# Second expert layer: tokens sorted without gaps, masked passes by tile and expert, norm in sorted order

**Profile.** The page is one execution under the profiler, slowest core; times in us unless marked ns, Lnnn a source line. Parts: engine busy times, 40 slices in busy tenths (PEclk is TensorE's granted clock), DMA queues, the critical chain, the costliest instruction groups (busy, mean ns, idle before and its releaser), DMA issues. The chain is left out here.

```text
span 859.0 us, 20505 instructions
## 1 busy us (share of the span) xinstructions
PE 715.8 (83%) x8024; PEld 359.3 (42%) x8024; DVE 658.8 (77%) x1317; ACT 526.6 (61%) x1028; POOL 238.3 (28%) x295
## 2 busy tenths in 40 slices
PE   5999978887736999963989999999999999946880
PEld 2333236553426999961412222222222222236770
DVE  7887985446875555537799999999999999664555
ACT  3763622365713444425629999999999999624453
POOL 0130010204216767552473300100000100006773
PEclk9999989997856999985958999999999999767995
DMA  3440010000082311221756650403300000032123
GB/s 101 98 100 3 1 24 5 4 3 1 0 302 95 110 48 50 38 61 60 205 129 148 170 126 2 88 16 75 73 16 2 2 2 9 4 128 84 50 50 101
DMA packets 40968, 55.47 MB, mean 65 GB/s; under 512 B 9210, under 2 KB 31234, under 8 KB 40490
## 3 DMA queue, kind: packets, MB, share of 16 engines
q1 hardware_dynamic: 36906, 46.04, 20.1%
q0 software_dynamic: 3968, 8.13, 3.5%
HBM read 35.22 MB, written 14.55 MB: 58 GB/s over the span
## 5 line engine op out<-in xcount | busy, mean ns | idle before, releaser
L1063 DVE TENSOR_REDUCE arena<-psum 128x1 f32<-128x1024 f32 x256 | 292.8, 1217 | 10.4 <-PE psum L932 10.4
L1201 ACT ACTIVATE arena<-psum 128x512 f32<-128x512 f32 x512 | 276.5, 597 | 18.7 <-PE psum L961 11.4
L932 PE MATMUL psum<-arena 56*128 56x512 bf16 x512 | 164.5, 404 | 4.7 <-DVE arena L1063 3.6
L974 PE MATMUL psum<-arena 128*32 128x256 f32 (+1 forms) x1944 | 163.4, 408 | 5.9 <-issue 5.9
L961 PE MATMUL psum<-arena 59*128 59x512 bf16 x512 | 158.4, 390 | 0.1
L369 PE MATMUL psum<-arena 128*128 128x128 f32 x808 | 108.1, 281 | 0.4 <-DVE arena L420 0.4
L369 PEld LDWEIGHTS psum<-arena 128*128 128x128 f32 x808 | 102.0, 198 | 0.7 <-DVE arena L420 0.7
L974 PEld LDWEIGHTS psum<-arena 128*32 128x32 f32 x1944 | 38.8, 108 | 107.5 <-issue 61.6
L932 PEld LDWEIGHTS psum<-arena 56*128 56x128 bf16 x512 | 28.9, 95 | 115.6 <-DVE arena L1063 97.9
L485 POOL DMA_INDIRECT rows_y<-arena x62 | 62.6, 1009 | 37.7 <-DVE arena L434 31.9
L396 PE MATMUL psum<-arena 128*128 (+1 forms) x496 | 66.5, 277 | 2.8 <-ACT arena L464 2.0
(11 more groups left out here) (314 smaller groups left out, 1059.5 us busy)
## 6 DMA issues: line engine op xcount, KB each, us to landing
arena<-scr_q SPq DMA_DIRECT2D x32, 224.0 KB
arena<-scr_k SPq DMA_DIRECT2D x15, 448.0 KB
arena<-in_f_up SPq DMA_DIRECT2D x1, 4096.0 KB, 14.0
arena<-rows_y SPq DMA_DIRECT2D x12, 256.0 KB, 4.8
scr_q<-arena SPq DMA_DIRECT2D x6, 384.0 KB, 5.3
arena<-in_f_down SPq DMA_DIRECT2D x1, 2048.0 KB, 17.0
arena<-in_f_up SPq DMA_DIRECT2D x1, 2048.0 KB, 9.4
rows_x<-xn SPq DMA_DIRECT2D x5, 256.0 KB, 13.0
```

The lines of the kernel that those rows point to most:

```text
L932: mm = pe.matmul(ps[:, bank + half, :], q[rows, k, qh, h, qt * P:(qt + 1) * P], kk[rows, k, h, half * BLK:(half + 1) * BLK], start=True, s ...
L974: mm = pe.matmul(ps[32 * h:32 * h + 32, 7, at], va[:, kb, (st % NG) * HG + h, :], pt[:, (u % 3) * HG + h, at], start=kb == 0 and half != 1 ...
L1063: dve.tensor_reduce(mx[:, qh, h * 4 + qt:h * 4 + qt + 1], ps[:, bank:bank + 2, :].rearrange("p a b -> p (a b)"), X, ALU.max).then_inc(S("a ...
L1201: act.activation(pt[:, (u % 3) * HG + h, :], ps[:, bank_of(i), :], ACT.Exp, scale=float(HD) ** -0.5).then_inc(S("a1_exp"), 1)
```

**Starting point.**

- time, median of three runs: 855.79 us
- the profiled execution: its own time: 860.77 us
- the profiled execution: span of the core: 859.0 us
- busy in the span: TensorE (PE): 715.8 us (83%)
- VectorE (DVE): 658.8 us (77%)
- ScalarE (ACT): 526.6 us (61%)
- GpSimd (POOL): 238.3 us (28%)
- granted TensorE clock, mean of the span: 0.903
- granted clock, 780 to 790, 790 to 830, 840 to 859 us: 0.80, 1.00, 0.50

**Computes.**

```python
B, S, H = hidden_states.shape          # 2048 tokens of H = 128, already normalised; E = 8 experts
x = hidden_states.reshape(-1, H)
router_logits = x @ Wr.T
expert_idx = jnp.argmax(jax.nn.softmax(router_logits, axis=-1), axis=-1)
inter = jnp.zeros((x.shape[0], W1.shape[2]), dtype=x.dtype)      # 512 wide
for e in range(E):
    mask = (expert_idx == e)[:, None].astype(x.dtype)
    inter = inter + mask * jax.nn.gelu(x @ W1[e] + b1[e], approximate=False)
y = inter @ Wo + bo + x                # Wo is shared by the experts
mu = jnp.mean(y, axis=-1, keepdims=True)
var = jnp.mean(jnp.square(y - mu), axis=-1, keepdims=True)
out = (y - mu) * jax.lax.rsqrt(var + LN_EPS) * gamma + beta
...
x = x + _L1_ffn_ref(_layernorm(x, axis=-1), ...)   # the kernel's output
```

**Modification.**

- The list sorted by expert has no gaps: 16 tiles of 128 tokens. A tile may hold tokens of several experts, so each pair of tile and expert that occurs is one pass, at most 23; the program always makes 23. A pass computes the whole tile with one expert's matrix and adds its result into the tile through a 0/1 mask per token.
- A row in DRAM (`pairs`) is now 1 KB: the normalised token and the residual plus beta, which GpSimd adds up in the attention stage before (three blocks) and at the start of this one (the last). 16 gathers fetch both parts. All 16 tiles stay in SBUF.
- The bias goes into the Gelu: four activations of 128x128 on ScalarE, each with a per-partition bias read from the copied matrix (516 columns now), in place of VectorE's sum and one activation of 128x512.
- The statistics, the norm and the residual are computed tile by tile in sorted order between the passes, as soon as the last pass that can touch a tile is done. The root of the first groups is a power on GpSimd with one correction step on VectorE, of the last two a square root on ScalarE.
- 16 scatters write finished rows straight to the output. The store of results to DRAM, its loads and the four stores are gone.
- The first expert layer's helpers are split off and otherwise as before.

The core of the diff:

```diff
--- before.py
+++ after.py
...
+def columns_of(top):
+    return width_of(top) if top == 2 else NT
...
+def route1_dve(c):
+    name, s, dve, own, ps, S = "f1", c.mem, c.dve, c.own_dve, c.psum, c.sem
+    choose_dve(c, name, None, 1)
+    begin, below, begun, first_tile, rank = (s[v] for v in ("begin", "below", "more", "tiles", "rank"))
+    before, count = counts_of(c)
+    dve.wait_ge(S(name + "_counted"), 1)
+    dve_step(c, dve.tensor_tensor(below[:], s["lower"][:].rearrange("p (a b) -> p a b", b=NE),
+                                  count.unsqueeze(1).broadcast_to([P, NE, NE]), ALU.mult))
+    dve_step(c, dve.tensor_reduce(begin[:], below[:], X, ALU.add))
+    dve_step(c, dve.tensor_tensor(s["row"][:], begin[:].unsqueeze(1).broadcast_to([P, NT, NE]), before, ALU.add))
+    spots_dve(c, name, 1, (s["first"][:, 0:NT, :],))
+    dve_step(c, dve.tensor_scalar(begun[:], begin[:], 0.0, None, ALU.add))
+    dve_step(c, dve.tensor_scalar(first_tile[:], begun[:], 7, None, ALU.logical_shift_right))
+    own.on(dve.scalar_tensor_tensor(rank[:], first_tile[:], float(NT - 1), s["order"][:], ALU.min, ALU.subtract))
+    dve.wait_ge(S(name + "_found"), 1)
+    dve.tensor_scalar(s["source"][:], ps[:, 5, 0:NT], -1.0, 0.0, ALU.add, ALU.max).then_inc(S(name + "_sourced"), 1)
+    after, owner, steps, tile, place = (s[v] for v in ("after", "owner", "steps", "tile", "place"))
+    dve.wait_ge(own.sem, own.n)
+    over = lambda v: v[:].unsqueeze(2).broadcast_to([P, PASSES, NE])
+    each = lambda v: v[:].unsqueeze(1).broadcast_to([P, PASSES, NE])
+    dve_step(c, dve.tensor_tensor(after[:], over(steps), each(rank), ALU.is_ge))
+    dve_step(c, dve.tensor_reduce(owner[:], after[:], X, ALU.add))
+    own.on(dve.tensor_scalar(s["expert"][:], owner[:], -1.0, None, ALU.add))
+    dve_step(c, dve.scalar_tensor_tensor(tile[:], steps[:], float(NE + 1), owner[:], ALU.add, ALU.subtract))
+    dve.tensor_copy(s["tile_no"][:], tile[:]).then_inc(S(name + "_owned"), 1)
+    dve_step(c, dve.scalar_tensor_tensor(place[:], tile[:], float(P), s["number"][:, 0:1].broadcast_to([P, PASSES]), ALU.mult, ALU.add))
+    dve_step(c, dve.tensor_tensor(after[:], over(place), each(begin), ALU.is_gt))
+    dve_step(c, dve.tensor_reduce(place[:], after[:], X, ALU.add))
+    dve_step(c, dve.tensor_tensor(s["mask"][:], place[:], owner[:], ALU.is_equal))
...
+def rows1_sp(c, part, blocks):
     at = slice(blocks[0] * TPB, (blocks[-1] + 1) * TPB)
+    to = c.pairs.rearrange("(t p) (k d) -> p t k d", p=P, d=D)[:, at, part, :]
+    c.sp.dma_start(to, c.mem[("xn", "x")[part]][:, at, :]).then_inc(c.sem("f1_rows"), 16)
...
+PASSES = NT + NE - 1
+TURN_AT = (0, 1, 2, 3, 3, 4, 5, 5, 6, 7, 8, 8, 9, 10, 10, 11)
+GROUPS = ((0, 4), (4, 8), (8, 11), (11, 13), (13, 14), (14, 15), (15, 16))
+BY_POWER = 5
+VARIANCE_AT = (12, 16, 19, 21, 22, 23, 24)
+POWER_AHEAD = {4: 1, 8: 2, 11: 3, 13: 4}
+APPLY_AT = (13, 14, 15, 16, 17, 17, 18, 18, 20, 20, 21, 22, 22, 23, 24, 24)
...
+def tile_of_pass(c, engine, p):
+    return engine.value_load(c.mem["tile_no"][0:1, bass.ds(p, 1)], min_val=0, max_val=NT - 1)
...
+def ffn1_sp(c, w):
+    for name in ("up", "down"):
+        c.sp.dma_start(c.mem["e_" + name][:], w["f1_" + name]).then_inc(c.sem("f1_weights"), 16)
+    c.weights = 32
+    c.sp.wait_ge(c.sem("out"), 16 * NT)
...
 def ffn1_dve(c, x):
...
+    m, dve, own, ps, S = c.mem, c.dve, c.own_dve, c.psum, c.sem
...
+    route1_dve(c)
+    xs, xt, bn, mv, v, r, e = (m[k] for k in ("e_x", "e_xt", "bn", "mv", "f1_v", "f1_r", "f1_e"))
+    mask, biased = m["mask"], {}
+    dve.wait_ge(c.loads.sem, c.loads.n)
+    dve.wait_ge(S("f1_owned"), 1)
+    def take(k):
+        dve.wait_ge(S("f1_turned"), k + 1)
+        dve.tensor_copy(xt[:, k, :], ps[:, (4, 6)[k % 2], 0:P]).then_inc(S("f1_copied"), 1)
+        biased[k] = own.on(dve.tensor_tensor(xs[:, k, 0:D], xs[:, k, 0:D], m["f1_bo"][:], ALU.add))
+    def gain(p):
+        tile = bass.ds(tile_of_pass(c, dve, p), 1)
+        dve.wait_ge(own.sem, biased[min(p, NT - 1)])
+        if p:
+            dve.wait_ge(S("f1_ready"), p)
+        dve.wait_ge(S("f1_down"), p + 1)
+        y = merged(xs[:, tile, 0:D])
+        dve.scalar_tensor_tensor(y, ps[:, 5 + 2 * (p % 2), 0:P], mask[:, p:p + 1], y, ALU.mult, ALU.add).then_inc(S("f1_ready"), 1)
+    def statistics(k):
+        dve.wait_ge(S("f1_ready"), k + NE)
+        dve_step(c, dve.bn_stats(bn[:, k, :], xs[:, k, 0:D]))
+        own.on(dve.bn_aggr(mv[:, k, :], bn[:, k, :]))
+    def variance(g):
+        at = slice(*GROUPS[g])
         dve.wait_ge(own.sem, own.n)
...
+        dve.tensor_scalar(v[:, at], mv[:, at, 1], 1e-12, None, ALU.add).then_inc(S("f1_var"), 1)
+    def root(g):
+        at = slice(*GROUPS[g])
+        dve.wait_ge(S("f1_root"), g + 1)
+        if g < BY_POWER:
+            dve_step(c, dve.scalar_tensor_tensor(e[:, at], v[:, at], -0.5, r[:, at], ALU.mult, ALU.mult))
+            dve_step(c, dve.tensor_tensor(e[:, at], e[:, at], r[:, at], ALU.mult))
+            dve_step(c, dve.scalar_tensor_tensor(r[:, at], e[:, at], 1.5, r[:, at], ALU.add, ALU.mult))
         else:
...
+            dve_step(c, dve.reciprocal(r[:, at], r[:, at]))
+    def apply(k):
+        y = xs[:, k, 0:D]
+        dve_step(c, dve.scalar_tensor_tensor(y, y, mv[:, k, 0:1], m["f1_gamma"][:], ALU.subtract, ALU.mult))
+        dve.scalar_tensor_tensor(y, y, r[:, k:k + 1], xs[:, k, D:2 * D], ALU.mult, ALU.add).then_inc(S("f1_done"), 1)
+    for s in range(PASSES + 2):
+        for k in range(NT):
+            if TURN_AT[k] == s:
+                take(k)
+        if s >= 2:
+            gain(s - 2)
+        for k in range(NT):
+            if APPLY_AT[k] == s and k < NT - 2:
+                for g in range(len(GROUPS)):
+                    if GROUPS[g][0] == k:
+                        root(g)
+                apply(k)
+        if NE + 1 <= s:
+            statistics(s - NE - 1)
+        for g in range(len(GROUPS)):
+            if VARIANCE_AT[g] == s:
+                variance(g)
+    for k in (NT - 2, NT - 1):
+        root(len(GROUPS) - NT + k)
+        apply(k)
 def ffn1_act(c):
...
+    m, act, ps, S = c.mem, c.act, c.psum, c.sem
+    w, h, rs = m["e_w"], m["e_h"], m["rs"]
...
+    act.wait_ge(S("f1_owned"), 1)
+    act.wait_ge(S("f1_weights"), c.weights)
+    for s in range(PASSES + 1):
+        if s < PASSES:
+            e = expert_of(c, act, s)
+            if s >= 2:
+                act.wait_ge(S("f1_up"), s - 1)
+                act.wait_ge(S("f1_acted"), s - 1)
+            act.copy(w[:, s % 2, :], merged(m["e_up"][:, bass.ds(e, 1), :])).then_inc(S("f1_picked"), 1)
+        if s >= 1:
+            k = (s - 1) % 2
+            act.wait_ge(S("f1_up"), s)
+            for f in range(FC):
+                at = slice(f * P, (f + 1) * P)
+                z = act.activation(h[:, k, at], ps[:, k, at], ACT.Gelu, bias=w[:, k, F + f:F + f + 1])
+            z.then_inc(S("f1_acted"), 1)
     table_ahead(c)
...
+    for g in range(BY_POWER, len(GROUPS)):
+        at = slice(*GROUPS[g])
+        act.wait_ge(S("f1_var"), g + 1)
+        act.wait_ge(S("f1_root"), g)
+        act.activation(m["f1_r"][:, at], m["f1_v"][:, at], ACT.Sqrt).then_inc(S("f1_root"), 1)
+def ffn1_pool(c, x, out):
     pool, m, S = c.pool, c.mem, c.sem
...
+    xs, last = m["e_x"], slice(3 * TPB, NT)
+    c.own_pool.on(pool.memset(m["f1_half"][:], -0.5))
+    c.filled = c.own_pool.n
+    pool.wait_ge(S("n_row"), NT * c.turn + 2 * TPB)
+    pool.tensor_tensor(x[:, last, :], x[:, last, :], m["late"][:].unsqueeze(1).broadcast_to([P, TPB, D]), ALU.add).then_inc(S("f1_beta"), 1)
+    route_pool(c, "f1", 1)
+    pool.wait_ge(S("f1_rows"), c.rows)
+    pool.wait_ge(S("f1_sourced"), 1)
+    for k in range(NT):
+        index = bass.IndirectOffsetOnAxis(ap=m["source"][:, k:k + 1], axis=0)
+        pool.indirect_dma_start(xs[:, k, :], None, c.pairs, index).then_inc(S(f"f1_landed{k}"), 16)
+    def power(g):
+        at = slice(*GROUPS[g])
+        pool.wait_ge(S("f1_var"), g + 1)
+        pool.tensor_tensor(m["f1_r"][:, at], m["f1_v"][:, at], m["f1_half"][:].broadcast_to([P, at.stop - at.start]),
+                           ALU.pow).then_inc(S("f1_root"), 1)
+    power(0)
+    for k in range(NT):
+        if k in POWER_AHEAD:
+            power(POWER_AHEAD[k])
+        pool.wait_ge(S("f1_done"), k + 1)
+        index = bass.IndirectOffsetOnAxis(ap=m["source"][:, k:k + 1], axis=0)
+        pool.indirect_dma_start(out, index, xs[:, k, 0:D], None).then_inc(S("out"), 16)
 def ffn1_pe(c):
...
+    pe, ps, m, S = c.pe, c.psum, c.mem, c.sem
...
+    xs, xt, w, h = m["e_x"], m["e_xt"], m["e_w"], m["e_h"]
+    pe.wait_ge(S("f1_sourced"), 1)
+    def turn(k):
+        pe.wait_ge(S(f"f1_landed{k}"), 16)
+        if k >= 2:
+            pe.wait_ge(S("f1_copied"), k - 1)
+        pe.transpose(ps[:, (4, 6)[k % 2], 0:P], xs[:, k, 0:D], m["ident"][:]).then_inc(S("f1_turned"), 1)
+    def inner(p):
+        if p == 0:
+            pe.wait_ge(S("f1_owned"), 1)
```

(133 more changed lines are left out.)

196 lines of the change are left out of this document (69 added, 127 removed).

**Forecast.** ScalarE was taken to pace the passes: from 783 us, 23 passes of 2.35 us (54 us) to 837, then the last tile, end near 845, or 838 if TensorE paces. Span 843, 16 us less, hence 840 us, range 833 to 848.

**After the run.** Faster: a run takes 1.5% less time than it did.

The changed kernel takes 844.89 us (median of four runs, 839.14 to 845.42) where the kernel before takes 855.88 us: a ratio of 0.9848, 95% interval 0.9804 to 0.9892, 11.0 us faster. (The ratio compares the means of the runs, 843.6 and 856.6 us; the 11.0 us are the difference of the medians.) The profiled execution took 844.73 us, its span is 843.4 us.

The account below looks back on a forecast made before the run.

Parts of the forecast that it names:

- The return through DRAM and nearly all of the norm leave the path: End of the second expert layer: the 20 us of loads back, norm and stores after the last scatter mostly go.
- The term of the sum behind the last masked sum: End of the kernel: masked sum, statistics, root and norm of the last tile 3 us together, scatter 1.3, landing 2.2.
- VectorE's wait for slots costs the passes, and it goes: Passes of the second expert layer: VectorE loses 10.7 us to slots whose scatter has not landed; these waits go.
- ScalarE becomes the pacer, 0.41 us for each activation, 2.35 us a pass: Passes: matrix copy 0.62 us, four activations 1.63, with the handover about 2.35 us a pass, 54 us for 23.
- TensorE's floor stays: Passes stay 23, so two sets of matmuls stay 25.5 + 25.2 us, about 2.2 us a pass, less at full clock.
- the strongest way to a slower kernel: Late passes: VectorE and ScalarE hand over serially, 3.1 us a pass, 71 us, end 858 us; slower overall given 0.04.
- The sum with ScalarE as the pacer: Second expert layer: first hidden tile near 783, last Gelu near 837, then last matmuls and last tile; end near 845 us.

**Why the prediction was right in its outcome, and where its steps were not.**

The kernel became faster by 11.0 us, with a ratio of 0.9848 (0.9804 to 0.9892); 16 us were forecast as likeliest (840 us, range 833 to 848; measured 844.89). The span of the profiled execution was forecast at 843 us and came out at 843.4, and that is partly luck: 3.0 us of it arose ahead of the layer, in code that the change leaves alone. The forecast took the 16 us between the spans off the median of 855.8 us, but the profiled execution of the kernel before was itself a long one, 860.8 us.

**The main cause of the gain.** Statistics, norm, residual and stores now run between the passes in sorted order. Behind VectorE's last taking of a result from TensorE the kernel before needed 22.6 us (the last scatter, four loads back from DRAM, the sum, statistics, norm, four stores); the changed one needs 5.8. That it is the overlap, and not the return through DRAM alone, is shown by the changed kernel with its norm put behind the passes: 851.4 us, only 4.9 us under the kernel before, with 28.0 us behind the last masked sum. Its passes alone were 8.5 us shorter than those of the kernel before (51.3 us against 59.9 from the first gather to the last result), with 16 gathers and no scatter among them where 46 indirect DMAs stood; its end was 5.4 us longer.

**"The return through DRAM and nearly all of the norm leave the path".** The first half is right: the return is gone. The second half failed. The norm left the end of the kernel and stood in the passes instead, on VectorE, where leaving it out shortened the layer by 15.5 us, about 14.5 at the same clock. The term of the sum behind the last masked sum was nearly right: 3 us for the last tile, 1.3 for the scatter and 2.2 for its landing were forecast; from the last masked sum on it took 5.8.

**"VectorE's wait for slots costs the passes, and it goes".** This step failed (the forecast sum, built up from the new passes, does not rest on it). VectorE's wait for one of four result slots was there, 10.7 us, but behind it stood GpSimd with 46 indirect DMAs of about 1 us and 0.30 us between them, a nearly full queue: 60.1 of 61.4 us. With eight slots in the kernel before, the waits vanished and the time was 856.3 us against 855.85, ratio 0.9999; the layer was 1.8 us shorter. With seven of its 23 gathers left out it was 851.1 us, the layer 4.0 us shorter. So the waits for a landed scatter were mostly a sign that GpSimd had issued the scatter late. The Trainium skill, "DMA: Bandwidth & Descriptors", section "Anatomy of one DMA — SWDGE (gpsimd) path", calls the generation of descriptors small and variable and puts most of about 2 us of fixed cost into completion. The rows here differ for an indirect DMA of 128 rows: 0.97 us of GpSimd and 0.30 us between two of them, which sets the pace where 46 follow each other.

**"ScalarE becomes the pacer, 0.41 us for each activation, 2.35 us a pass".** This was mis-sized, and the pacer was another. The 92 activations took 26.3 us, 0.286 us each, so a pass costs ScalarE 0.62 + 1.14 us, and TensorE, at 0.89 + 0.89 us in the chain and with the turning of tiles besides, is level with it or above: from 800 to 810 us TensorE was busy 10.00 us of 10 and ScalarE 8.85. The 0.41 us came from a row of the norm before, where each activation had two operands per partition, scale and bias; the new one has only a bias. (The two also differ in function and in where their input lies, and no run took these apart.) The Trainium skill, "ScalarE: Activation LUTs", section "What ACT_TABLE_LOAD costs", gives 280 ns + 0.833 ns per element for an activation with one such operand, about 93 ns more for a second, and an overlap of 93 ns between two in a row. An estimate from these figures for 128 elements is 387 ns each and 294 ns from one to the next; the trace agrees within 6%, with a mean of 367 ns and 286 ns.

**"TensorE's floor stays".** Right: 26.7 + 25.7 us of matmuls, and with the norm left out VectorE took the last result 51.4 us after the first gather, each result as soon as TensorE had it.

**VectorE was forecast only as the strongest way to a slower kernel.** (That case was put at 858 us for passes of 3.1 us; with the forecast's own start of 783 us and 7.6 us behind, 71 us of passes give 862.) It is the main reason why the gain is not larger. In the last seven or so passes its list is masked sum (a pass's result added into its tile), statistics, two norm operations, sometimes a root, with a wait for its own result (a drain) behind most of them and a register load of about 0.7 us ahead of the masked sum. The last two passes cost it 4.0 and 3.9 us. TensorE then waits for it, and when TensorE is done VectorE is still 6 us behind. With the norm left out the layer was 15.5 us shorter (826.7 us in all). Two ways to relieve VectorE were measured alone. Without the power on GpSimd, which VectorE waits for, the layer was 3.4 us shorter, 2.3 at the same clock. With the tile taken from a constant in place of VectorE's register loads it was 3.3 us shorter; this is no share of the 15.5 us, as the kernel without the norm keeps these loads. How the rest divides into arithmetic, drains and the last tile was not measured.

**Why the sum still came out close.** From the first gather to the end 66.4 us were forecast and 69.8 measured. The sum with ScalarE as the pacer was 61.5 us to the end of TensorE's matmuls and 6.5 behind it; the forecast took 1.6 off the total. Measured were 57.6 and 12.2 us. The passes until TensorE's end were forecast too long by about 4 us, because an activation costs 0.286 us and not 0.41, and the time behind it too short by about 6, because VectorE was late. That the two nearly cancel is luck. The clock has a part too: by the fourth pass TensorE was 1.9 us later than in the kernel before, mostly because the granted clock rose 3.4 us later, and no term of the sum held this.

**What to carry to other kernels.**

A wait that ends with a landed DMA may be a wait for the engine that issued it. Add up the issuing engine's busy time and the fixed gap before each of its instructions; where that fills the stretch, more buffers change little (four slots more, 1.8 us of the layer), and fewer DMAs change more (seven gathers less, 4.0 us).

Work that is folded into a loop in the shade of another engine is free only while the engine that does it keeps up in order. List per iteration all that the engine has to pass through (register loads, drains, waits for slower engines), not its busy time: VectorE was 67% busy from 820 to 830 us and set the pace.

When a row is borrowed to size a new instruction, compare the operands, the function and where the input lies as well as the shape: 128x128 cost 0.41 us in one row and 0.286 in the other.

When two traces are compared from one instruction on, compare the granted clock behind it too. Here a third of what one experiment seemed to show, 1.1 of 3.4 us, was the clock.

**What the runs showed of the hardware.**

**The granted clock of one stretch, far from the change, moves the time by 4.5 us.** About 14 us behind the last long reduction of the attention stage TensorE is in a stretch of 10 us that one execution ran at 1.2 GHz and another at 2.4. First the profiled kernel before, then the changed kernel without the power on GpSimd (columns as above):

```profile
719.10:733.00 13.90, 12.67 (x83) 3.49 (x79) 13.24 (x32) 12.01 (x25) 1.13 (x5) 0.99 0.09 18
733.00:743.00 10.00, 10.00 (x40) 2.85 (x32) 9.48 (x30) 4.88 (x10) 0.00 (x0) 0.50 0.00 0
743.00:776.57 33.57, 19.05 (x159) 9.72 (x151) 18.95 (x74) 14.08 (x30) 1.24 (x5) 0.75 0.28 109
```

```profile
718.40:732.30 13.90, 12.67 (x83) 3.46 (x79) 13.24 (x32) 12.02 (x26) 1.13 (x5) 1.00 0.11 23
732.30:742.30 10.00, 10.00 (x66) 2.92 (x59) 9.48 (x30) 8.57 (x18) 0.00 (x0) 1.00 0.00 0
742.30:771.40 29.10, 14.70 (x127) 8.28 (x124) 19.81 (x74) 10.32 (x23) 6.09 (x11) 0.68 0.49 157
```

TensorE did the same work before in both (12.67 us of 13.90) and was busy throughout the 10 us; with the clock at 0.50 it got 40 matmuls done, with 1.00 it got 66. From that reduction to the first gather it is 57.5 us in one and 53.0 us in the other. Among the eight profiled executions five show about 57.4 us and three (norm left out, norm behind the passes, no power) about 52.9. The code of this stretch is the same in all of them up to a few small additions on GpSimd in the changed ones. What decides between the levels is open. It may also be why three of the four times of the changed kernel lie at 845 us and one at 839: the profiled one, 844.7 us, had the slower stretch, and the others have no trace. It is why the layers are compared from their first gather.

**The clock also rose at different places in the same layer.** At the first gather the granted clock was 0.50 in all eight. It rose to 1.00 at 7.4 us behind it in the three kernels with the old layer, at 10.8 us in two with the new one, and at 8.5 to 8.7 us in the other three, the same three whose earlier stretch was short. Between the kernels with the new layer, TensorE's fourth pass moved with it by about 1 us. What sets the place is open.

**Powers on GpSimd are slow for their size.** 128x4 elements took 1.05 us and 128x1 took 0.58 us, against 0.16 us for VectorE's operations on the same tiles.
